# Retention queries computed in the retention stage, last context rows turned once, seeds by ScalarE, registers by piece

**Trace summary.** How to read it: one execution, slowest core, us unless ns; L and a number is a source line. 1 busy time by engine, 2 the same in 40 slices (tenths; PEclk the granted TensorE clock), 3 DMA queues, 4 the chain that set the end, 5 groups by cost and what they waited for, 6 DMA issues and landing times.

```text
span 938.7 us, 20432 instructions
## 1 busy us (share of the span) xinstructions
PE 873.8 (93%) x5882; PEld 734.9 (78%) x5882; DVE 578.9 (62%) x1450; ACT 539.5 (57%) x1063; POOL 201.9 (22%) x627
## 2 busy tenths in 40 slices
PE   5899999999973559999999999999999999999995
PEld 4677777777752358888888888888888888899995
DVE  1366666666649735656565655556566666788865
ACT  3456666556533726566665646464666666677760
POOL 3122222222216314111020111121111110122200
PEclk9899999999995869999999999999999999999998
DMA  8844444444303497343424244242222333366584
GB/s 282 271 150 153 152 152 151 151 151 151 103 2 112 147 295 255 91 149 101 156 91 158 91 140 128 85 164 91 90 90 90 91 96 107 113 182 181 181 309 183
DMA packets 93145, 137.01 MB, mean 146 GB/s; under 512 B 4098, under 2 KB 55426, under 8 KB 92546
## 3 DMA queue, kind: packets, MB, share of 16 engines
q1 hardware_dynamic: 93058, 136.00, 44.8%
HBM read 123.41 MB, written 8.39 MB: 140 GB/s over the span
## 4 chain that ended last, share of the span: by engine, by line
PE 63%; DVE 4%; DMA 1%; issue 1%; ACT 0%; SPq 0%; DVEq 0%; ACTq 0%
PE pair L1297 28%; PE pair L1270 28%; PE pair L1279 3%; PE pair L1304 3%; DVE x_rows L1361 1%; DVE bn L859 1%; DVE ret_q L850 1%; DMA own_a<-in_L_ffn_Wa_dram 1%; PE pair L83 1%; PE pair L747 0%; DVE pool_w L871 0%; PE pair L739 0%; ACT ret_q L810 0%; DVE bn L863 0%; DVE x_all L854 0%
## 5 line engine op out<-in xcount | busy, mean ns | idle before, releaser
L1233 DVE TENSOR_TENSOR h_lo<-pair,h_hi 128x512 fp32r<-128x512 f32 (+1 forms) x224 | 133.2, 603 | 174.7 <-ACT pair L1165 166.3
L1164 ACT ACTIVATE h_hi<-pair 128x512 fp32r<-128x512 f32 (+1 forms) x224 | 118.4, 528 | 163.6 <-PE pair L1270 163.3
L1075 POOL COPY cols<-xnT 128x64 f32 x368 | 100.6, 327 | 453.3 <-issue 453.3
L1297 PE MATMUL pair<-h_hi,wb_hi 128*128 128x512 f32 (+1 forms) x448 | 160.1, 357 | 1.7 <-issue 1.7
L1270 PE MATMUL pair<-x_hi,wa_hi 128*128 128x512 f32 (+1 forms) x448 | 160.2, 358 | 0.0
L1270 PE MATMUL pair<-x_lo,wa_hi 128*128 128x512 f32 (+1 forms) x448 | 159.1, 355 | 0.0
L1270 PE MATMUL pair<-x_hi,wa_lo 128*128 128x512 f32 (+1 forms) x448 | 159.1, 355 | 0.0
L1297 PE MATMUL pair<-h_lo,wb_hi 128*128 128x512 f32 (+1 forms) x448 | 159.1, 355 | 0.0
L1297 PE MATMUL pair<-h_hi,wb_lo 128*128 128x512 f32 (+1 forms) x448 | 159.0, 355 | 0.0
L1165 ACT ACTIVATE pair<-pair 128x512 f32<-128x512 f32 (+1 forms) x224 | 117.7, 526 | 0.0
L1196 DVE SCALAR_TENSOR_TENSOR acc<-pair,slot_w,acc 128x64 f32 x408 | 90.4, 275 | 32.8 <-PE pair L1304 27.1
(11 more groups left out here) (201 smaller groups left out, 1247.8 us busy)
## 6 DMA issues: line engine op xcount, KB each, us to landing
acc<-in_ctx_dram SPq DMA_DIRECT2D x32, 1024.0 KB
raw_a<-in_L_ffn_Wa_dram SPq DMA_DIRECT2D x56, 512.0 KB, 3.6
raw_b<-in_L_ffn_Wb_dram SPq DMA_DIRECT2D x56, 512.0 KB, 3.9
own_a<-in_L_ffn_Wa_dram SPq DMA_DIRECT2D x16, 512.0 KB, 6.0
own_b<-in_L_ffn_Wb_dram SPq DMA_DIRECT2D x16, 512.0 KB, 6.9
x_all<-in_x_dram SPq DMA_DIRECT2D x8, 512.0 KB, 6.8
xnT<-in_ctx_dram SPq DMA_DIRECT2D x32, 128.0 KB
out_dram<-x_all SPq DMA_DIRECT2D x8, 512.0 KB, 3.0
```

The lines of the kernel that those rows point to most:

```text
L1075: last = eng.tensor_copy(dst[:, :, (first + j) * T:(first + j + 1) * T], m.xnT[:, :, ds(v[j], T)])
L1164: act.activation(h_s[fc % 4][0][:, 0:n], hidden, ACT.Gelu_apprx_tanh).then_inc(gelu_done, 1)
L1233: dve.tensor_tensor(lo, psH[fc % 4][:, 0:size(t) * T], hi.bitcast(F32), ALU.subtract).then_inc(h_lo, 1)
L1297: last = pe.matmul(psZ[r][dc][:, 0:n], wb_s[q][a][:, fc, dc * P:(dc + 1) * P], h_s[fc % 4][b][:, 0:n], start=(fc == 0 and k == 0), stop=(f ...
```

**Timings so far.**

- median of 3 runs: 939.24 us
- the profiled execution's own time: 940.69 us
- its span: 938.7 us
- PE busy: 873.8 us (93%)
- PEld busy: 734.9 us (78%)
- DVE busy: 578.9 us (62%)
- ACT busy: 539.5 us (57%)
- POOL busy: 201.9 us (22%)

**Reference program.**

```python
x = x + xattn(layernorm(x), ctx, Wq, Wkv)          # ctx: 128 x 257 x 256, softmax over 257 keys
h = layernorm(x)
Q, K, V = h @ Wq, h @ Wk, h @ Wv                   # retention
m = einsum('btd,bt->td', K, V.sum(-1))
s[t] = gamma * s[t-1] + m[t]                       # scan over the 32 time steps
S = states.reshape(-1, T).T
x = x + S[None] * Q
h = layernorm(x)
w = top3(softmax(tanh(h.mean(1) @ W1 + b1) @ W2 + b2))   # one choice per sequence
x = x + h + sum_e w[:, e] * (gelu(h @ Wa[e]) @ Wb[e])
```

**Change tried.**

- The query matmul leaves the attention steps. The turned rows of all groups are kept in `xn2T` (the place of `ret_q`), with `a_wq` beside them, and `queries(i)` in the retention stage computes a chunk into two banks of PSUM, in two halves. VectorE scales each half out of PSUM into the same buffer. The turns of the rows into `xnT` have two banks in place of four. `s_rows` lies in SBUF.
- The 128 last context rows are loaded once, turned once before the steps, and a part of the result is copied in each step.
- ScalarE copies `xnT` into `acc` in 8 parts, in place of four DMAs.
- VectorE loads the registers of a tile for each of its 4 pieces, just before the piece.

```diff
     ctx_rows = [lent_acc[:, i * CR:(i + 1) * CR].rearrange("p (b c d) -> p b c d", b=GB, c=2) for i in range(NR)]
     ctxT = [lent_xnT[:, i * CT:(i + 1) * CT].rearrange("p (b c n) -> p b c n", b=GB, c=DC) for i in range(2)]
     last_rows = [lent_xnT[:, 2 * CT + i * D:2 * CT + (i + 1) * D] for i in range(NR)]
-    ctx_last = ring("ctx_last", [GB, D], NR)
+    last_all, lastT = sb("last_all", [B, D]), sb("lastT", [P, DC, B])
     xn = ring("xn", [P, D])
     xnT = ring("xnT_a", [P, DC, P])
     qT = ring("qT", [P, DC, P])
...
     bn6a, bn2a, rstd_a = ring("bn6a", [P, 6]), ring("bn2a", [P, 2]), ring("rstd_a", [P, 1])
     bn6b, bn2b, rstd_b = ring("bn6b", [P, 6]), ring("bn2b", [P, 2]), ring("rstd_b", [P, 1])
     nmr_a = ring("nmr_a", [P, 1])
...
+    a_wv = sb("a_wv", [P, DC, D])
     w_T = ring("w_T", [P, 2, D], 3)
     qk = sb("qk", [P, DC, D])
     wv_sum = sb("wv_sum", [P, D])
...
+    psY = psum[6][:, 0:D]
     psPV = psum[7][:, 0:D]
 
...
 
                 wait_for(sp, pv_ready, g - (NR - 1))
                 sp.dma_start(ctx_rows[r][:, :, :, :], rows_v[:, ds(g * GB, GB), :, :]).then_inc(ctx_in[r], 16)
-                sp.dma_start(ctx_last[r][:, :], last_v[ds(g * GB, GB), :]).then_inc(ctx_in[r], 16)
                 sp.dma_start(last_rows[r][:, :],
                              last_v[ds(g * GB, GB), :].unsqueeze(1).to_broadcast([GB, T, D])).then_inc(ctx_in[r], 16)
 
             load(0, 0)
-            for t, v in ((a_wv, w["a_wv"]), (a_wq, w["a_wq"]), (m.a_wk, w["a_wk"])):
+            sp.dma_start(last_all[:, :], last_v).then_inc(last_in, 16)
+            for t, v in ((a_wv, w["a_wv"]), (m.a_wq, w["a_wq"]), (m.a_wk, w["a_wk"])):
                 sp.dma_start(t[:, :, :], by_chunk(v)).then_inc(w_in, 16)
...
             def retention_weights(i):
 
                 if i == 0:
+                    pe.wait_ge(last_in, 16)
+                    for dc in range(DC):
+                        last = turn(pe, psP[:, dc * P:(dc + 1) * P], last_all[:, dc * P:(dc + 1) * P], ident[:, :])
+                    last.then_inc(last_turned, 1)
                     pe.wait_ge(w_in, 16 * W_LOADS)
                     turn_weight(2, a_wv)
...
                     last.then_inc(pv_turned, 1)
                 if front:
                     wait_for(pe, pT_ready, c)
-                    wait_for(pe, ctx_in[r], (f - r) * (48 // NR) + 48)
+                    wait_for(pe, ctx_in[r], (f - r) * (32 // NR) + 32)
                     wait_for(pe, ctxT_ready[2], f)
                     turn_context(f, r, (0, 1))
-                    for dc in range(DC):
-                        last = turn(pe, psL[:, dc, :], ctx_last[r][:, dc * P:(dc + 1) * P], ident[0:GB, 0:GB])
-                    last.then_inc(last_turned, 1)
                     wait_for(pe, xn_ready, f + 1)
                     wait_for(pe, qT_ready, f)
                     for dc in range(DC):
                     last.then_inc(xn_turned, 1)
                 if back:
                     wait_for(pe, pvT_ready, b + 1)
-                    wait_for(pe, r_copied, a)
+                    wait_for(pe, x2_ready, b)
                     for dc in range(DC):
                         last = pe.matmul(psY, pvT[even][:, dc, :], x_wkv[:, dc, D:2 * D], start=(dc == 0),
                                          stop=(dc == DC - 1))
                 if last_one:
                     wait_for(pe, xn2_ready, a + 1)
                     wait_for(pe, pvT_ready, b + 1 if back else NG)
+                    if not back:
+                        wait_for(pe, xn2T_ready, a)
                     for dc in range(DC):
                         last = turn(pe, psT[:, dc, :], xn2[odd][:, dc * P:(dc + 1) * P], ident[:, :])
                     last.then_inc(xn2_turned, 1)
                 if mid:
                     wait_for(pe, p_ready, c + 1)
-                    if front:
-                        wait_for(pe, lastT_ready, f + 1)
+                    if isinstance(c, int) and c == 0:
+                        pe.wait_ge(last_copied, 1)
                     for h in range(2):
                         last = turn(pe, psP[:, h * P:(h + 1) * P], probs[odd][:, h * P:(h + 1) * P], ident[:, :])
                     last.then_inc(p_turned, 1)
                 if front:
                     turn_context(f, r, (2, 3))
-                if last_one:
-                    wait_for(pe, xn2T_ready, a + 1)
-                    wait_for(pe, x2_ready, b + 1 if back else NG)
-                    for dc in range(DC):
-                        last = pe.matmul(psR, xn2T[odd][:, dc, :], a_wq[:, dc, :], start=(dc == 0), stop=(dc == DC - 1))
-                    last.then_inc(r_done, 1)
                 if front:
                     wait_for(pe, xnT_ready, f + 1)
                     for ec in range(DC):
...
                                    accum_out=rowsum[odd][:, :]).then_inc(p_ready, 1)
                 if last_one:
                     wait_for(act, xn2_turned, a + 1)
-                    wait_for(act, r_done, a - 1)
-                    copy(xn2T[odd][:, :, :], psT).then_inc(xn2T_ready, 1)
+                    copy(xn2T[:, ds(a * DC, DC), :], psT).then_inc(xn2T_ready, 1)
                 if front:
                     context_copy(f, even, 2)
                     context_copy(f, even, 3)
-                if last_one:
-                    wait_for(act, r_done, a + 1)
-                    copy(ret_q[:, ds(a * D, D)], psR).then_inc(r_copied, 1)
                 if front:
                     wait_for(act, q_done, f + 1)
                     wait_for(act, s_done, f - 1)
                     copy(qT[even][:, :, :], psX).then_inc(qT_ready, 1)
                 if isinstance(i, int) and i == 0:
+                    act.wait_ge(last_turned, 1)
+                    copy(lastT[:, :, :], psP[:, 0:DC * P].rearrange("p (c b) -> p c b", c=DC)).then_inc(last_copied, 1)
                     copy_weight(2)
                 if isinstance(i, int) and i == 1:
                     act.wait_ge(w_product, 2)
...
                     dve.tensor_scalar(nmx[odd][:, :], mx[odd][:, :], -SCALE, None, ALU.mult).then_inc(nmx_ready, 1)
                 if front:
                     context_copy(f, even, 0)
-                    wait_for(dve, last_turned, f + 1)
+                    if isinstance(f, int) and f == 0:
+                        dve.wait_ge(last_copied, 1)
                     wait_for(dve, s_done, f - 1)
-                    dve.tensor_copy(ctxT[even][:, :, :, 2 * P:KEYS].rearrange("p b c o -> p c (b o)"), psL) \
-                        .then_inc(lastT_ready, 1)
+                    dve.tensor_copy(ctxT[even][:, :, :, 2 * P:KEYS].rearrange("p b c o -> p c (b o)"),
+                                    lastT[:, :, ds(f * GB, GB)]).then_inc(lastT_ready, 1)
                 if back:
                     wait_for(dve, y_done, b + 1)
                     wait_for(dve, rinv_done, b + 1)
...
     C = 4
     NCH = NG // C
     QS = D // T
-    x_all, q_all, xnT = m.x_all, m.ret_q, m.xnT
+    x_all, q_all, xnT = m.x_all, m.xn2T, m.xnT
+    xn2T = m.by_group(m.xn2T)
+    s_rows = sb("s_rows", [P, D])
     vT = sb("vT", [P, DC, GB, T])
     bn6, bn2 = sb("bn6", [P, NG, 6]), sb("bn2", [P, NG, 2])
     norm, var_eps = sb("norm", [P, NCH, 2, C]), sb("var_eps", [P, C])
...
 
     psV = psum[0][:, 0:DC * T].rearrange("p (c t) -> p c t", c=DC)
     psM = psum[1][:, 0:D]
-    s_rows = psum[2][:, 0:D]
     psPool, psShift = psum[3][:, 0:D], psum[1][:, 128:129]
     psMean = psum[1][:, 256:512].rearrange("p (c b) -> p c b", c=DC)
-    psX = psum[4:8]
+    psX, psR = psum[4:6], psum[6:8]
     psH, psLg, psCnt, psPos, psW, psCol, psFirst = psum[0][0:HID, 0:B], psum[1][:, 0:E], psum[1][:, 64:64 + E], \
         psum[2][:, 0:E], psum[7][:, 0:NSLOT], psum[6][0:2, 0:NSLOT], psum[0][0:2, 256:256 + FIRST]
 
...
 
         for i in range(NCH):
             if i not in ON_DVE:
-                pool.wait_ge(q_scaled, i + 1)
+                pool.wait_ge(q_scaled, 2 * i + 2)
                 pool.tensor_tensor(x_c[:, :, i, :], x_c[:, :, i, :], q_c[:, :, i, :], ALU.add) \
                     .then_inc(x3_by_pool, 1)
             if i > 0:
...
         for i in range(NCH):
             wait_x3(sp, i)
             sp.dma_start(x3_out_c[:, :, i, :], x_c[:, :, i, :]).then_inc(m.x3_stored, 16)
-        sp.wait_ge(pads_made, 2)
-        for i0, i1 in ((0, NCH - 2), (NCH - 2, NCH)):
-            sp.wait_ge(xn_copied, 2 * i1)
-            for dc in range(DC):
-                sp.dma_start(acc_c[:, dc, :, i0:i1, :], xnT_c[:, dc, :, i0:i1, :]).then_inc(m.acc_seeded, 16)
         sp.wait_ge(m.x3_stored, 16 * NCH)
+        sp.wait_ge(xn_copied, 2 * NCH)
 
     def on_pe(pe):
         pe.wait_ge(m.decayed, 2)
         for dc in range(DC):
             last = pe.matmul(psV[:, dc, :], m.u_rows[:, dc * P:(dc + 1) * P], m.decay[:, :], start=True, stop=True)
         last.then_inc(v_done, 1)
+
+        def queries(i):
+
+            for h in range(2):
+                wait_for(pe, q_scaled, 2 * i + h - 1)
```

(86 more changed lines are left out.)

**Estimate beforehand.** The prediction took TensorE, busy 100 of 100 us, as the bound in attention. Its terms, -27 + 33 - 5 = +1 us, gave about 940.5 us, in a range of 926 to 954.

**After the run.** The edit cost 0.86% of the run time.

The kernel with the change takes 945.99 us (median of 9 runs, 943.82 to 952.18), against 938.62 us before (9 runs, 937.21 to 939.93): the ratio is 1.0086, 95% interval 1.0069 to 1.0102, so it is slower by 7.4 us. The prediction named 940.5 us as the likeliest time, in a range of 926 to 954, with slower at 0.49. The profiled execution took 946.02 us, its span is 944.3 us.

A forecast was written before the change was run, and what follows sets the result against it.

The forecast's parts named there:

- lighter attention steps: Attention: taking query matmuls off TensorE saves about 0.87 us in each of 31 steps, about 27 us.
- a retention stage in lockstep: Retention stage: query work, scaling, moments, pooling and turns run one after the other, delaying the fifth chunk's weights by 33 us.
- attention's drain: End of attention, where a query matmul and its copy stood last: 2 us saved, counted inside the 33 us.
- seeds off the DMA queues: Before the experts: with ScalarE seeding, the first expert weights need not wait 7.87 us; 5 us taken off.
- the registers: VectorE's register loads by piece: said to cost nothing on the end.
- A round: Retention stage, per chunk: 3.5 + 2.8 + 1.8 = 8.1 us at full clock, about 10.5 us expected with pauses; before, about 3.9.
- the lower clock: Retention stage: pauses lower TensorE's clock, taking the time per chunk from 8.1 to about 10.5 us.
- VectorE's turn: Retention stage, per chunk: the rest of scaling, moments and weights on VectorE, 2.8 us.
- the turns of the last rows: Attention: 0.28 us a step on TensorE, counted as nothing because the turn of the probabilities behind them waits for ScalarE's chain.

**Why the prediction was right in its side and low in its size.**

**What was predicted, and what each term measured.** The sum was -27 us for lighter attention steps, +33 us for a retention stage in lockstep (with 2 us saved at attention's drain counted in), -5 us for seeds off the DMA queues, and nothing for the registers: +1 us, put at about 940.5 us (939.24 and 1 make 940.2). The kernel took 945.99 us against 938.62, +7.4 us.

**The main cause of the slowdown was priced at zero.** The prediction said that register loads by piece cost nothing on the end. They cost 5.6 us: the kernel before with this part alone took 944.69 us against 939.13, and the whole change with this part undone took 940.06. So "slower" came true by luck: the parts that had a price add up to a difference that is not clear of noise (ratio 1.0014, interval 0.9998 to 1.0029), and what made the kernel slower is the part that was said to cost nothing. The prediction gave no row for that; VectorE was busy 62% of the span and hardly on the chain, and I looked no further. But 62% is an average over tiles of three sizes. In a tile of 16, TensorE's work hides the loads: up to 809 us, near the end of the tiles of 16, TensorE's groups of matmuls start within 0.1 us of each other in the traces of before and after. In a tile of 8 TensorE has half the work, while VectorE splits as many weights, and it had only about 2 us of idle time in 11.55. There the loads ahead of the first piece hold it about 0.9 to 1.3 us, its later `h_lo` (the low part of the hidden values, which TensorE needs next) come late, TensorE's weight loads wait for them 17 times, and a tile takes 12.02 us: 3.5 us in sum by the end of these tiles. The last tile's combine has nothing to hide behind at all. There the wait before the first turn goes from 1.7 to 3.4 us. Pieces two to four of such a tile show no gap while weights or rows are split ahead of them (an operation of 0.7 to 1.2 us); in the last tile of 8, where none are left to split, they show gaps of 0.63 to 0.99 us. This fits the Trainium skill, Perfetto Trace Analysis, section "DVE / Act Engine Instruction", by which the sequencer pushes an instruction into a wait queue and is then ready for the next one. That the loads run under the operation ahead of them is my reading of these gaps. The change also moved the loads from the tile's start to behind the wait for TensorE, and no run tells this place from the splitting into four.

**The lockstep in the retention stage was forecast rightly, and it ate the whole gain.** The query matmuls of chunk i+3 stand before the pooling of chunk i, the pooling waits for weights that VectorE makes after scaling chunk i+3, so each round is TensorE's work plus VectorE's. A round was forecast at 8.1 us at full clock and about 10.5 us with the clock falling in the pauses. Measured: four rounds from 271.51 to 312.10 us, 10.1 us each, at a granted clock of 0.84 from 248 to 312 us. In the last three of them the chain was 6.8 to 6.9 us a round on TensorE, where the same work took 5.1 us at a granted clock of 1.00 in the kernel with one chunk more in hand. So by estimate 1.7 us of a round are the lower clock (forecast 2.4), and the rest, VectorE's turn, was 2.9 to 4.2 us (forecast 2.8). One chunk more in hand, by a change of order alone, brought a round to 5.1 us (5.8 for the first) and the kernel from 945.99 to 926.78 us. So the exchange of 64 matmuls from one busy stage to an idle one was nearly worthless mainly because of where they were put in line.

**The gain in attention was a little undersized.** Forecast 27 us and 2 at the drain (the last steps, where the stage empties), measured 28.3 and 3.8, 32.1 in sum: in the steady part a step went from 7.70 to 6.73 us, 0.97 us less, not 0.87. Which of the two parts gave the 0.97 is open: the query matmuls had 1.03 us a step in the trace before, and no run takes out the turns of the last rows (0.28 us, counted as hidden) alone.

**The seeds were right.** ScalarE makes the copies into `acc` in place of DMA, so that the first expert weights land sooner. Forecast -5 us; alone on the kernel before, seeding by ScalarE gave 939.13 to 934.01 us, -5.1. In the whole change, the way from the first plan to the first wide tile shrank by 6.0 us.

**One term was missing, and only the trace shows it.** From the pooling of the fifth chunk to the first plan the path grew by 4.4 us. The turns of normalised rows have two banks in place of four. Near the end TensorE stands 2.82 us before the turns of the last rows until ScalarE has copied the ones before, and the routing matmul is next in its order. ScalarE's copy waits in turn for the exponential, which waits for VectorE's maxima. No run isolates this; that the first wide tile starts at 350.0 us in both traces says only that the terms up to there cancel: -32.1 + 33.7 + 4.4 - 6.0 = 0.

**What stays open.** 5.6 us of the 7.4 are the registers. The remaining 1 to 2 us lie within the runs' scatter: with the registers whole the ratio is 1.0014, with an interval that reaches 0.9998.

**What to carry to other kernels.**

Work moved off a bound engine's busy stage into an idle one may be lost again if it stands in line where something waits for it: trace the loop of waits through both in-order engines, and keep one item more in hand than the loop needs. A small per-piece overhead (a register load, a wait) on an engine "busy 62%" must be checked in the tightest tile and in the last one, where nothing follows to hide it; an average over tile sizes hides both. See also on which side of a long wait the overhead stands: here it went from ahead of one to behind it. When a change has several parts, put a price on each, the dull ones too: here the part not worked out was the one that decided.

**What the hardware showed that I had not expected.**

- TensorE's clock is lower behind pauses of about 3 to 4 us inside otherwise busy rounds. Two windows of the kernel after (length, then the busy time and count of PE, PEld, DVE, ACT and POOL, the granted clock, the DMA share and GB/s):

```profile
288.00:292.00 4.00, 1.10 (x20) 0.29 (x18) 2.84 (x11) 0.62 (x2) 0.61 (x2) 1.00 0.00 0
292.00:296.00 4.00, 4.00 (x19) 3.59 (x16) 0.00 (x0) 2.54 (x5) 2.98 (x2) 0.57 0.01 2
```

  The pause itself shows a granted clock of 1.00, the work behind it the lower one. Half a microsecond at a time: TensorE is idle from 277.5 to 281.5 us at 1.00, works from 282 to 285 us at 0.50 (1.2 GHz) and from 285.5 us at 1.00 (2.4 GHz) again. On the chain eight query matmuls took 3.8 to 4.8 us in these rounds, and 3.5 us in the reordered kernel. The whole change also scatters more than the kernel before (8.4 us against 2.7 us over nine runs each); its slowest run had a mean granted clock of 0.960, its fastest 0.973. The Trainium skill, TensorE: Matmul & The Clock Gate, section "What's actually happening", says that one and the same kernel shows a different number of matmuls at the lower clock at its start from run to run. The scatter would fit that, but no run shows which matmuls were slow in each.
- Scaling 512 elements per partition from PSUM by the strided state in SBUF took VectorE 1,032 ns, while 1,024 elements from SBUF by the state in PSUM had taken 1,208 ns. Two halves cost 0.86 us a chunk more than the one whole. Which of the placements does it was not tried.
- Behind the last matmuls of a tile, the load of a single register between two pieces of the sum shows as 0.48 us of idle time on VectorE, of two as 0.92 us, of four as 1.14 us. From one piece to the next that is 0.77, 1.40 and 2.00 us, with one, two and four sums in a piece.
